# A two-layer attention and feed-forward kernel: mask as a product, all heads ahead of the experts, transposes joined, last block folded into the one before

## The chip, the cores and the metric

The kernel runs on one core of a Trainium2 chip. The metric is the device time of one execution in microseconds (us), the median of three runs.

## The reference

The input x is 2 sequences of 512 rows of 512 values. Two layers follow each other. Cut to what matters:

```python
xn = layernorm(x)                                        # layer 0
Q, K, V = xn_heads * sign(bv_q), * sign(bv_k), * sign(bv_v)   # 4 heads of 128
attn = where(causal, sigmoid(4 * Q @ K.T / sqrt(128)), 0)
s = attn @ V
g = silu(expert_w[argmax(gate)] @ xn + expert_b)         # 8 experts, one for each row
x = x + s * g
xn = layernorm(x)                                        # layer 1
q, k, v = rope(xn @ Wq.T), rope(xn @ Wk.T), xn @ Wv.T    # 32 heads, 8 key heads
p = softmax(where(|i - j| < 128, -inf, q @ k.T / sqrt(128)))
s = (p @ v) @ Wo.T
gate = softmax(xn @ W_gate.T); thr = sigmoid(xn @ W_thr + b_thr) / 8
w = relu-like(gate - thr), scaled to sum 1               # 8 weights for each row
z = xn @ W_base.T + b_base + 2 * sum_e w_e (xn @ A_e.T) @ B_e.T
out = x + s * silu(z)
```

In the real reference the attention of layer 1 and its windows run within each sequence of 512.

## The kernel before

Rows lie in 8 tiles of 128 (NT = 8), 4 tiles for each sequence (TB = 4). Each product of two f32 matrices is made of three matmuls on high and low halves in fp32r (mm3, L64: lines 66, 67, 68 of every row below). ScalarE (ACT) copies the high half out of PSUM, VectorE (DVE) or GpSimd (POOL) subtracts it to get the low half. Every wait between engines is written out by hand as a semaphore count, and each engine runs its own list in order. SyncE (SP) issues nearly all transfers in order.

**Block A** (L241) is layer 0 and the norm of layer 1. After the first norm, TensorE (PE) makes gate logits and the scores of head 0; DVE picks each row's expert (gate, L710; routing, L727), POOL scatters the rows to 15 slots in DRAM (L466), ordered by expert. Eight (sequence, head) pairs are worked in a software pipeline: the scores of head n+1, the outputs of head n, the turned output of head n-1. On DVE split_weights (L690) multiplies the diagonal 128x128 blocks of the sigmoids by the triangle (L694), then copies the high halves (L700) and subtracts (L703). On ACT sigmoids (L544) fills the one buffer af. Six heads (EARLY, L54) run ahead of the 15 expert tiles, two (tail) behind them. POOL makes query rows (query_rows, L438) and the low halves of the values (value_low, L449, both sequences ahead of the scatter). Each expert tile loads 1 MB of weights through a ring of four 1 MB slots; its result is stored to DRAM (L392) through two buffers. Behind the experts POOL gathers the rows back (L487), DVE forms x + s*g for tiles 0 to 3 (add_residual, L811), POOL and DVE for tiles 4 to 7, in pieces of 256 columns (READY, L55). The second norm takes tiles 0 to 3 (statistics, scales), then 4 to 7; its low halves (norm1.low, L834) all come behind both. PE turns tiles 4 to 7 after the first projection (L968 to L974).

**Block B** (L977) is the attention of layer 1: 8 key heads times 2 sequences are 16 pairs, each pair 4 stages (i = 0 to 3) of 128 query rows and 4 heads, in 4 turns, three of them in a loop. In a stage (turn, L1477) PE issues: scores of heads 0 to 2 of the next stage; the first half of the filler (FILLERS, L1030: the projections of the next pair, two full ones in stages 0 and 1, a half at each place in 2 and 3); scores of head 3, which waits until head 0's exponential has been taken from the same bank; values; the second filler; transposes of the next stage's weights, chunks 0 and 1, 8 of 128x128 (turn_weights, L1445), which wait for pr_first and pr_last; the output projection, 12 matmuls of 512; transposes of chunk 2, 4 of them. The chunks go through two banks (turned_bank, L1064). On DVE a stage is: maxima 0, 1, 2; inverses; maximum 3; the first rope of the stage (rope, L1297: cosine product L1302, two sine products L1304), in stages 0 and 1 alone; inverses; norm_last (L1332), which gives pr_last; out_low; the second rope (stages 0 to 2); turned_low (L1340) of chunks 0 and 1; accumulate (L1352); turned_low of chunk 2. The rope sum is POOL's (L1144). In the last pair 8 small products (small_product, L1432) fill the two places, two to a stage. FFN_SPLITS (L1097) sets where the weights of layer 1's feed-forward are split.

**Block C** (L1517) starts when all engines have ended block B. It loads the biases and x1 back from DRAM, works out the gate on 8 tiles at once (16 short DVE steps, three table loads on ACT: Sigmoid, Exp, Silu), makes 8 base products of 12 matmuls and 8 low-rank products of 3, with one lone transpose (L1634) ahead of each, adds and stores.

Of the kernel before, what the change touches and what calls it, by code (L numbers as in the profile page):

```python
# [20 lines left out]
ACT = mybir.ActivationFunctionType  # L21
# [24 lines left out]
SMALL_PAD = 256  # L46
HIDDEN = -3.0e38
# [6 lines left out]
EARLY = 6  # L54
READY = (EARLY - H0) * P  # L55
LO_AT = 32

# [49 lines left out]
def program(nc, A):  # L107
    with ExitStack() as outer:
# [18 lines left out]
        block_b(nc, A, sem, sb, PS, ident, xT, kept)  # L127
        block_c(nc, A, sem, sb, PS, ident, xT, kept, x1_rows, x1_stored)
# [112 lines left out]
def block_a(nc, A, sem, sb, PS, ident, xT, kept, spills, x1_rows, x1_stored):  # L241

    x_slots, expert_out = spills
    with ExitStack() as ctx:
# [21 lines left out]
        sT = [sb(ctx, f"sT{i}", [P, T]) for i in range(2)]  # L266

# [40 lines left out]
        bind_rows, bind_turned, bind_ready, eb_ready = (sem(n) for n in ("bind_rows", "bind_turned", "bind_ready", "eb_ready"))  # L308
        eb_hi, eb_blank = sem("eb_hi"), sem("eb_blank")
# [31 lines left out]
        LAST_ODD, LAST_EVEN = SLOT_TILES - 2, SLOT_TILES - 1  # L341
# [9 lines left out]
        def q_of(n):  # L351

            return q[n % 2] if n < EARLY else q[(n - EARLY + 1) % 2]

        def xf_of(n):

            return xf[n % TB] if n < EARLY else xf[2 + (n - EARLY) % 2]

        def late_ready(t):

            return (x1_late, t - TB + 1) if t < TB + 2 else (x1_pool, t - 1)
# [72 lines left out]
        def _(pool):  # L434
# [3 lines left out]
            def query_rows(n):  # L438
# [3 lines left out]
                if EARLY > n >= TB:  # L442
                    pool.wait_ge(q_ready, n - TB + 1)
                elif n >= EARLY:
                    pool.wait_ge(q_ready, EARLY if n < EARLY + 2 else n - 1)
# [14 lines left out]
            value_low(1)  # L460
# [7 lines left out]
            for n in range(TB, EARLY):  # L468
                query_rows(n)
# [5 lines left out]
            for n in range(EARLY, min(EARLY + 2, NH)):  # L475
                query_rows(n)

            for n in range(EARLY + 2, NH):
                query_rows(n)

            pool.wait_ge(y_stored[0], 16 * ((SLOT_TILES + 1) // 2))
            pool.wait_ge(y_stored[1], 16 * (SLOT_TILES // 2))
            pool.wait_ge(o_full, TB)
            for t in range(NT):
                if t == TB + 2:
                    pool.wait_ge(q_ready, NH)
                pool.indirect_dma_start(yg[t], None, expert_out, bass.IndirectOffsetOnAxis(slot_i[:, t:t + 1], 0)  # L487
                                        ).then_inc(yg_in[t], 16)
            pool.wait_ge(s_done, EARLY)
            for t in range(TB, NT):  # L490
                pool.wait_ge(yg_in[t], 16)
                pool.tensor_tensor(y[:, t, 0:READY], y[:, t, 0:READY], xn[:, t, 0:READY], ALU.mult).then_inc(scaled, 1)
                pool.wait_ge(scaled, t - TB + 1)
                pool.wait_ge(x_in[t], 32)
                pool.tensor_tensor(x[:, t, 0:READY], x[:, t, 0:READY], y[:, t, 0:READY], ALU.add).then_inc(x1_pool, 1)
            pool.wait_ge(s_done, NH)
            for t in range(TB + 2, NT):
# [1228 lines left out]
```

## Time and profile before

| | us |
|---|---|
| median of 3 runs (1063.06 to 1064.47) | 1064.1 |
| the profiled execution, its own time | 1063.96 |
| its span, first to last instruction | 1062.2 |
| PE busy / weight loads | 979.7 / 824.4 |
| DVE, ACT, POOL busy | 784.5, 538.9, 478.6 |
| mean granted TensorE clock | 0.981 of 2.4 GHz |

The span lies 1.8 us below the execution's own time. Busy times overlap: a PE matmul is shown until its modelled end, so the distance between the starts of two matmuls says more than the duration of one. In timeline rows the first number is the start, the second the time covered, then engine, line, operation, output and inputs, shape, and how many instructions were merged (x8); in brackets how long the engine idled ahead of it and what ended that.

### The profile page before, as it was taken

How to read it: one execution, taken by the hardware profiler on the slowest of the kernel's cores; microseconds unless marked ns; L12 is line 12 of the kernel's file. 1: busy time of each engine (PE TensorE's matmuls, PEld its weight loads, DVE VectorE, ACT ScalarE, POOL GpSimd, SP SyncE). 2: the span in 40 equal slices, each digit the busy share in tenths (PEclk: the TensorE clock that was granted, in tenths of full speed). 3: DMA queues.
4: the chain of work that ended last, by engine and by line, in shares of the span. 5: the costliest groups of instructions: out<-in, count | busy, mean ns of one | idle time of the engine just before them, and what ended most of it. 6: DMA issues, size and time to landing. Idle time of an engine off the chain costs nothing. (4 is left out here: it accounts for less than half of the span.)

```text
span 1062.2 us, 16929 instructions
## 1 busy us (share of the span) xinstructions
PE 979.7 (92%) x4989; PEld 824.4 (78%) x4989; DVE 784.5 (74%) x1683; ACT 538.9 (51%) x1218; POOL 478.6 (45%) x468
## 2 busy tenths in 40 slices
PE   4688966799999999999999999999999999999986
PEld 3577645578888888888888878888888888888975
DVE  6779867677878686868787868787778777787535
ACT  4559843445454544454455444545545454545522
POOL 1723452655444463546353635463544354443304
PEclk9899996999999999999999999999999999999998
DMA  9328961211100111011000100110111010001032
GB/s 333 114 70 292 402 228 69 77 40 41 31 21 11 41 30 33 1 51 31 21 21 31 30 22 22 30 31 21 31 30 31 11 40 23 7 4 40 10 90 80
DMA packets 36503, 67.49 MB, mean 64 GB/s; under 512 B 4381, under 2 KB 5417, under 8 KB 36409
## 3 DMA queue, kind: packets, MB, share of 16 engines
q1 hardware_dynamic: 32400, 57.90, 16.8%
q0 software_dynamic: 1280, 4.20, 1.2%
q10 hardware_dynamic: 2728, 4.24, 1.1%
q8 instruction: 47, 0.77, 0.3%
q14 instruction: 48, 0.39, 0.1%
HBM read 52.16 MB, written 14.16 MB: 62 GB/s over the span
## 5 line engine op out<-in xcount | busy, mean ns | idle before, releaser
L1144 POOL TENSOR_TENSOR ropes<-ropes 128x512 f32<-128x512 f32 x80 | 104.5, 1306 | 232.8 <-DVE ropes L1304 232.8
L1219 ACT ACTIVATE pr<-PS,nmax 128x384 f32<-128x384 f32 x256 | 146.6, 580 | 120.7 <-DVE nmax L1319 120.6
L1231 ACT ACTIVATE pT_hi<-PS 128x512 fp32r<-128x512 f32 x192 | 107.1, 593 | 161.1 <-PE PS L1454 161.1
L1340 DVE TENSOR_TENSOR pT_lo<-PS,pT_hi 128x512 fp32r<-128x512 f32 x192 | 126.7, 688 | 56.4 <-ACT pT_hi L1231 54.9
L66 PE MATMUL PS<-xT_hi,wp_hi 128*128 128x512 f32 x384 | 151.4, 394 | 10.3 <-DVE ropes L1304 5.3
L68 PE MATMUL PS<-xT_hi,wp_lo 128*128 128x512 f32 x384 | 151.9, 396 | 0.0
L67 PE MATMUL PS<-xT_lo,wp_hi 128*128 128x512 f32 x384 | 151.9, 395 | 0.0
L1304 DVE TENSOR_TENSOR ropes<-PS,sin 64x512 f32<-64x512 f32 x160 | 110.2, 689 | 5.0
L1454 PE MATMUL PS<-ident,pr 128*128 128x128 f32 x768 | 106.1, 274 | 6.4 <-issue 5.3
L1454 PEld LDWEIGHTS PS<-ident,pr 128*128 128x128 f32 x768 | 88.5, 140 | 29.3 <-issue 18.0
L66 PE MATMUL PS<-wo_hi,oT_hi 128*128 128x512 f32 x256 | 105.6, 413 | 0.0
L1319 DVE CUSTOM_DVE_ANT_0 PS<-PS,both 128x384 f32<-128x384 f32 x128 | 68.9, 579 | 46.0 <-PE PS L68 43.5
L68 PE MATMUL PS<-wo_hi,oT_lo 128*128 128x512 f32 x256 | 100.7, 393 | 0.0
L67 PE MATMUL PS<-wo_lo,oT_hi 128*128 128x512 f32 x256 | 99.9, 390 | 0.0
L1151 POOL TENSOR_SCALAR pr<-pr,rinv 128x384 f32<-128x384 f32 x128 | 73.9, 592 | 51.1 <-DVE rinv L1326 51.1
L66 PE MATMUL PS<-kT_hi,qT_hi 128*128 128x384 f32 x256 | 92.5, 361 | 4.4 <-issue 2.7
L1139 POOL TENSOR_TENSOR wp_lo<-raw,wp_hi 128x512 fp32r<-128x512 f32 x46 | 59.1, 1300 | 76.4 <-ACT wp_hi L1194 76.4
L66 PEld LDWEIGHTS PS<-xT_hi,wp_hi 128*128 128x128 f32 x384 | 73.0, 190 | 25.1 <-DVE ropes L1304 6.2
L68 PE MATMUL PS<-kT_hi,qT_lo 128*128 128x384 f32 x256 | 86.4, 337 | 0.0
L67 PE MATMUL PS<-kT_lo,qT_hi 128*128 128x384 f32 x256 | 86.1, 336 | 0.0
L68 PEld LDWEIGHTS PS<-xT_hi,wp_lo 128*128 128x128 f32 x384 | 73.0, 190 | 15.5
L67 PEld LDWEIGHTS PS<-xT_lo,wp_hi 128*128 128x128 f32 x384 | 72.9, 190 | 13.7
(253 smaller groups left out, 2195.0 us busy)
## 6 DMA issues: line engine op xcount, KB each, us to landing
raw<-in_attn_w SPq DMA_DIRECT2D x80, 256.0 KB, 2.7
raw<-in_expert_w SPq DMA_DIRECT2D x32, 256.0 KB, 6.0
x<-in_expert_w SPq DMA_DIRECT2D x28, 256.0 KB, 6.1
x<-in_x SPq DMA_DIRECT2D x16, 256.0 KB, 5.1
x_slots<-y ACTq DMA_DIRECT2D x1, 3840.0 KB, 12.2
xn<-x_slots SPq DMA_DIRECT2D x15, 256.0 KB, 6.2
expert_out<-y SPq DMA_DIRECT2D x15, 256.0 KB, 6.6
x_spill<-x SPq DMA_DIRECT2D x8, 256.0 KB, 2.0
```

What stands on the lines that cost most here:

```text
L66: pe.matmul(out, w[0], m[0], start=start, stop=False)
L67: pe.matmul(out, w[0], m[1], start=False, stop=False)
L68: return pe.matmul(out, w[1], m[0], start=False, stop=stop)
L1139: pool.tensor_tensor(halves[1][:, :], raw[:, slot, :], f32(halves[0][:, :]), ALU.subtract).then_inc(wb_lo, 1)
L1144: pool.tensor_tensor(full[m % 2][:, :], full[m % 2][:, :], rot[m % 2][:, :], ALU.add).then_inc(roped, 1)
L1151: pool.tensor_scalar(pr[par][:, h, :], pr[par][:, h, :], rinv[par][:, h:h + 1], 1.0, ALU.mult, ALU.mult).then_inc(pr_first, 1)
L1219: act.activation(pr[par][:, h, :], PS[:, SC[h], 0:WIN], ACT.Exp, bias=nmax[par][:, h:h + 1], scale=-1.0, accum_out=rsum[par][:, h:h + 1]). ...
L1231: act.activation(pT[0][:, c, :], PS[:, bank, :], ACT.Copy).then_inc(pT_hi, 1)
L1304: dve.tensor_tensor(rot[m % 2][to:to + HALF, :], PS[at:at + HALF, PJ + j % 2, :], sin[to:to + HALF, :], ALU.mult).then_inc(rope_read, 1)
L1319: dve.tensor_tensor_reduce(PS[:, SC[h], 0:WIN], PS[:, SC[h], 0:WIN], mask(i), -SCALE, 3.0e38, ALU.add, ALU.min, nmax[par][:, h:h + 1]).the ...
L1340: dve.tensor_tensor(pT[1][:, c, :], PS[:, bank, :], f32(pT[0][:, c, :]), ALU.subtract).then_inc(pT_lo, 1)
L1454: ins = pe.transpose(PS[:, bank, h * P:(h + 1) * P], pr[par][:, h, c * P:(c + 1) * P], ident[:, :])
```

## The change

In words:

- **Mask.** Two tables are made once on DVE: unit (the identity) and ahead_of (0 where a key may be seen, -2^100 where not). Each of the four score banks of a head gets one more matmul of 128 columns. The sigmoid of what is masked is 0, and the DVE product by the triangle is gone.
- **Heads.** All 8 heads run ahead of the experts; tail, EARLY and READY are gone. POOL's value_low(1) moves behind the scatter and query_rows(4), all further query rows come ahead of the experts. Of the late residual tiles, 4 and 5 are whole on POOL and 6 and 7 whole on DVE, behind scales(0); norm1.low of tiles 0 to 3 comes ahead of the statistics of 4 to 7.
- **Transposes.** The 12 transposes of a stage are issued together ahead of the output projection, chunk order 2, 0, 1, into banks 3, 4 and 2; bank 2 also takes the scores of head 2, which so wait for chunk 2's low half.
- **Rope.** The first rope of a stage is cut in two: cosine where it was, sines behind norm_last.
- **Third block.** Block C is gone. Small products 0 to 3 go into the last stage of the last pair but one, 4 to 7 into stage 0 of the last pair, base products 0 and 1 into stage 1, the turned hidden rows, low-rank 0 to 2 and base 2 into stage 2, the rest into stage 3, ahead of the last output projection, which is made in two halves of 256 columns in two banks. The threshold's sigmoid is made from Exp. hw is two POOL products of 512 columns, hT two groups of four transposes. The split of the feed-forward weights is moved up by two or three stages. x1 comes back through three buffers.

The diff, cut to its core:

```diff
-            for n in range(TB, EARLY):
+            query_rows(TB)
+            value_low(1)
+            for n in range(TB + 1, NH):
                 query_rows(n)
...
-            pool.wait_ge(o_full, TB)
+            pool.wait_ge(o_full, NH)
+            pool.wait_ge(xg_turned, SLOT_TILES)
...
-            run_heads(range(EARLY))
+            run_heads(range(NH))
...
+            dve.tensor_scalar(ahead_of[:, :], tri[:, :], -1.0, FAR, ALU.add, ALU.mult).then_inc(masks_ready, 1)
+            dve.tensor_copy(unit[:, :], ident[:, :]).then_inc(masks_ready, 1)
...
-                step(dve.tensor_tensor(diag, diag, tri[:, :].unsqueeze(1).broadcast_to([P, TB, P]), ALU.mult))
...
             norm1.scales(dve, step, 0)
-            dve.wait_ge(s_done, NH)
-            for t in range(TB, TB + 2):
-                finish_late(t)
+            for t in range(TB + 2, NT):
+                add_late(t)
+            for t in range(TB):
+                norm1.low(dve, t)
             norm1.statistics(dve, step, 1, lambda t: dve.wait_ge(*late_ready(t)))
...
                     mm3(pe, PS[:, j, col0(j):], [v[:, h, keys] for v in xT],
-                        [v[:, col0(j):] for v in q_of(n)], True, True).then_inc(s_full, 1)
+                        [v[:, col0(j):] for v in q_of(n)], True, False)
+                    pe.wait_ge(masks_ready, 2)
+                    pe.matmul(PS[:, j, P * j:P * (j + 1)], unit[:, :], ahead_of[:, :], start=False, stop=True).then_inc(s_full, 1)
...
-        SC, TW, OB = (0, 1, 2, 0), 3, 7
+        SC, TW, OB = (0, 1, 2, 0), (3, 4, 2), 7
+        TURN_ORDER = (2, 0, 1)
...
-        FFN_SPLITS = {(2, 1): (0, 1), (2, 2): (2, 3), (3, 0): (4, 5), (3, 1): (6, 7), (3, 2): (8,)}
+        FFN_SPLITS = {(2, 0): (0, 1), (2, 1): (2, 3), (2, 2): (4, 5), (2, 3): (6, 7), (3, 0): (8,)}
+        FFN_ORDER = (0, 1, 2, 3, NT - 1, 4, 5, 6)
...
+            sp.wait_ge(v_turned, LAST_PAIR + 1)
+            sp.dma_start(bias, A["base_b"].partition_broadcast(P).rearrange("p o n -> p (o n)")).then_inc(bias_in, 16)
+            sp.wait_ge(x1_stored, 16 * NT)
+            sp.wait_ge(sb_full, GQ * TB * LAST_PAIR)
+            for n in range(X1_SLOTS):
+                load_x1(n)
...
                     if ra is not None:
-                        rope(gg, pp + 1, ra)
+                        rope_cos(gg, pp + 1, ra)
                     if stage_follows:
                         inverses(gg, *following(pp, i), 1)
                         norm_last(gg, *following(pp, i))
+                    if ra is not None:
+                        rope_sin(gg, pp + 1, ra)
+                    if ending and i == 2:
+                        for b in range(BATCH):
+                            hidden_low(b)
+                    if ending and i == TB - 1:
+                        add_bias(3)
+                        add_x1(0)
+                        add_bias(4)
+                        add_x1(1)
                     out_low(gg, pp, i)
...
+                    if ending and i == 1:
+                        adapt()
+                    if ending and i == 2:
+                        add_bias(0)
+                        add_bias(1)
+                        add_bias(2)
...
+                        add_x1(6)
+                        last_rows(0)
+                        add_x1(7)
+                        last_rows(1)
...
+                    if SC[h] == TW[2] and not (isinstance(s, int) and s == 0):
+                        pe.wait_ge(pT_lo, CHUNKS * (s - 1) + 1)
...
+            def base(n):
+                t = FFN_ORDER[n]
+                pe.wait_ge(wb_lo, WB0 + ATTN_TILES + 2 * KD)
+                if n < 2:
+                    pe.wait_ge(small_done, NT - 1 + n)
+                else:
+                    pe.wait_ge(z_ready, n - 1)
...
+            def low_rank(n):
+                b, at = FFN_ORDER[n] // TB, FFN_ORDER[n] % TB * P
+                pe.wait_ge(wb_lo, WB0 + ATTN_TILES + 2 * KD + 1)
+                pe.wait_ge(hT_lo, b + 1)
...
+            def turn_hidden(b):
+                pe.wait_ge(hw_ready, b + 1)
+                pe.wait_ge(pT_lo, CHUNKS * LAST_STAGE)
...
                     if stage_follows:
-                        turn_weights(gg, *following(pp, i), (0, 1))
+                        turn_weights(gg, *following(pp, i))
+                    if smalls:
+                        small_product(3)
                     out_project(gg, pp, i)
                     if i == TB - 1 and pair_follows:
                         turn_values(gg, pp + 1)
-                    if stage_follows:
-                        turn_weights(gg, *following(pp, i), (2,))
```

## Rows read from the trace of the kernel before

**Rows 1.** Windows: engine busy times, granted clock, DMA share, rate, two stretches

```profile
215.00:310.00 95.00, 94.33 (x478) 80.08 (x477) 73.51 (x161) 47.90 (x116) 49.94 (x49) 1.00 0.13 36
...
59.00:62.50 3.50, 3.36 (x13) 3.13 (x14) 3.34 (x10) 2.40 (x6) 0.00 (x0) 0.54 0.92 286
```

**Rows 2.** Timeline of PE in one stage 0 of block B

```profile
326.03 0.39 PE L68 MATMUL PS<-xT_hi,wp_lo 128*128 128x512 f32 x1
326.58 1.09 PE L1454 MATMUL PS<-ident,pr 128*128 128x128 f32 x8 [0.16 <-issue]
...
327.42 0.48 PE L66 MATMUL PS<-wo_hi,oT_hi 128*128 128x512 f32 x1
327.74 0.39 PE L67 MATMUL PS<-wo_lo,oT_hi 128*128 128x512 f32 x1
...
330.26 0.60 PE L1454 MATMUL PS<-ident,pr 128*128 128x128 f32 x4
330.61 0.42 PE L66 MATMUL PS<-kT_hi,qT_hi 128*128 128x384 f32 x1
```

**Rows 3.** Waits, 215 to 980 us: us in total, times, longest

```profile
PEld PS L1454 <- issue: 16.5, 30, 0.6
```

**Rows 4.** Timeline of DVE in the same stage

```profile
323.01 1.41 DVE L1304 TENSOR_TENSOR ropes<-PS,sin 64x512 f32<-64x512 f32 x2
...
324.65 1.69 DVE L1332 TENSOR_SCALAR pr<-pr,rinv 128x384 f32<-128x384 f32 x2
...
329.01 1.29 DVE L1340 TENSOR_TENSOR pT_lo<-PS,pT_hi 128x512 fp32r<-128x512 f32 x2
```

**Rows 5.** Timeline of weight loads: head 3 of a stage 3

```profile
358.70 0.19 PEld L66 LDWEIGHTS PS<-kT_hi,qT_hi 128*128 128x128 f32 x1 [0.19 <-ACT pr L1219]
```

**Rows 6.** Timeline of DVE and PE while the experts are chosen and in the heads

```profile
38.35 1.19 DVE L723 TENSOR_TENSOR oh<-oh,route 128x64 f32<-128x64 f32 x1
39.57 0.22 DVE L724 TENSOR_REDUCE m<-oh 128x8 f32<-128x64 f32 x1
...
54.74 4.54 DVE L703 TENSOR_TENSOR a_lo<-y,a_hi 128x512 fp32r<-128x512 f32 x4
...
59.87 0.68 DVE L694 TENSOR_TENSOR y<-y,tri 128x512 f32<-128x512 f32 x1
...
63.84 0.39 PE L66 MATMUL PS<-a_hi,xv_hi 128*128 128x512 f32 x1
...
68.09 0.39 PE L66 MATMUL PS<-a_hi,xv_hi 128*128 128x512 f32 x1
...
75.90 0.60 PE L932 MATMUL PS<-ident,xn 128*128 128x128 f32 x4
```

**Rows 7.** From the experts to block B: gathers, their landing, statistics, first transposes

```profile
146.30 1.18 POOL L487 DMA_INDIRECT xv_hi<-expert_out,slot_i  x1 [0.30 <-issue]
...
xv_hi<-expert_out,slot_i POOLq DMA_INDIRECT x4, 4.0
...
163.50 2.46 DVE L183 BATCH_NORM_STATS2 st<-x 128x6 f32<-128x512 f32 x4
...
214.65 0.66 PE L1454 MATMUL PS<-ident,pr 128*128 128x128 f32 x4 [0.97 <-DVE pT_lo L1340]
```

**Rows 8.** Waits of PE, 978 to 1056 us: us in total, times, longest

```profile
PE PS L1634 <- DVE hw L1600: 2.2, 1, 2.2
PE PS L66 <- DVE hT_lo L1608: 1.7, 2, 1.0
PE PS L66 <- PEq L987: 1.1, 1, 1.1
```

**Rows 9.** Timeline of PE and DVE in block C

```profile
1036.24 0.27 PE L1634 MATMUL PS<-ident,hw 128*128 128x128 f32 x1
...
1054.85 0.40 PE L68 MATMUL PS<-wo_hi,hT_lo 128*128 128x512 f32 x1
...
1056.24 3.42 DVE L1619 TENSOR_TENSOR x<-x,attn 128x512 f32<-128x512 f32 x3
```

More of the change, by code:

```diff
@@ L632, in _ @@
                 gate_out(j)
-            tail = range(EARLY, NH)
-            for n in tail[:2]:
-                query_high(n)
-            if tail:
-                sigmoids(EARLY)
             for c, (high_half, _) in enumerate(kept.wp):
@@ L801, in _ @@
                     select_bias(j + 2)
-            tail = range(EARLY, NH)
-            for n in tail[:2]:
-                query_low(n)
-            for n in tail:
-                if n + 1 in tail and n > EARLY:
-                    query_low(n + 1)
-                split_weights(n)
             def add_residual(t):
@@ L914, in _ @@
             count_tokens()
-            for n in range(EARLY):
-                if n + 1 < EARLY:
+            for n in range(NH):
+                if n + 1 < NH:
                     scores(n + 1)
@@ L1167, in turn @@
                         pool.tensor_tensor(halves[1], whole, f32(halves[0]), ALU.subtract).then_inc(wb_lo, 1)
+                    if in_last(pp, last) and i == 1:
+                        hidden_rows()
+                    if in_last(pp, last) and i == TB - 1:
+                        for n in range(ON_POOL):
+                            gate_rows(n)
             split_low(weight_tile(0, 0, FIRST_SPLIT))
@@ L1256, in turn @@
                         value_high(gg, pp + 1)
-                    if smalls:
-                        small_out(smalls[1])
+                    if ending and i == TB - 1:
+                        for n in range(5, NT):
+                            silu(n)
                     for tile in splits(gg, pp, i, last):
@@ L1453, in turn_weights @@
+            def turn_weights(gg, pp, i):
+                s, par = TB * (PP * gg + pp) + i, (TB * pp + i) % 2
+                pe.wait_ge(pr_first, 2 * s + 2)
+                pe.wait_ge(pr_last, 2 * s + 2)
+                if not (isinstance(s, int) and s == 0):
+                    pe.wait_ge(pT_lo, CHUNKS * s)
+                if isinstance(s, int) and s == LAST_STAGE:
+                    pe.wait_ge(hT_lo, BATCH)
+                for c in TURN_ORDER:
                     for h in range(GQ):
-                        ins = pe.transpose(PS[:, bank, h * P:(h + 1) * P], pr[par][:, h, c * P:(c + 1) * P], ident[:, :])
+                        ins = pe.transpose(PS[:, TW[c], h * P:(h + 1) * P], pr[par][:, h, c * P:(c + 1) * P], ident[:, :])
@@ L1461, in values @@
                 pe.wait_ge(wo_done, WD0 + s)
[L1462 to L1463 removed]
+                for n, c in enumerate(TURN_ORDER):
+                    pe.wait_ge(pT_lo, CHUNKS * s + n + 1)
                     tile = (i + 1 + c) % TB
[L1465 removed]
+                    ins = mm3(pe, PS[:, OB, :], [x[:, tile, :] for x in v], [x[:, c, :] for x in pT], n == 0, n == CHUNKS - 1)
                 ins.then_inc(pv_full, 1)
```

509 lines of the change are left out of this document (269 added, 240 removed).

## The prediction

> **What bounds the kernel now.** I read the table of stretches first. In block B, 72 % of the span, PE is busy 94.3 of 95 us, at the full clock of 2.4 GHz [rows 1]. There a matmul of 512 columns starts 0.23 us after the one before it, so whatever takes no PE time costs nothing, and only gaps between PE starts can be won. I then read PE's timeline for starts that lie further apart. In stages 0 and 1 of a pair the first transpose starts 0.55 us after the last projection matmul (326.03 to 326.58), 0.32 more than its 0.23 [rows 2]. The list of waits shows weight loads for these transposes held up 30 times [rows 3]: two stages in each of 15 pairs. The first matmul after any transposes is followed by the next at 0.32 instead of 0.23 (327.42, 327.74) [rows 2], once after the eight and again after the four. At both ends PE is not full: in block A it waits for DVE and the gathers, in block C for the gate's chain [rows 6 to 8].
>
> **Block B, the sines behind norm_last.** What holds the transposes is pr_last: norm_last runs from 324.65 to 326.34, behind sines of 1.41 us [rows 4]. With the sines behind it, it can end 1.4 us sooner, and the need is for 0.3. Gain 30 x 0.32 = 9.6. Who is later: POOL's rope sum, by norm_last's length, and out_low, which keeps its place in the sum of DVE's work and is needed only after 12 transposes.
>
> **Block B, transposes joined.** Four transposes take 0.35 us (330.26 to 330.61), 0.09 each, whether alone or joined [rows 2]; what goes is one of the two restarts, 0.09 in each of 63 stages: 5.4. New are two waits. PE's turn_weights wants all earlier low halves, and values has waited for those already: nothing. Scores of head 2 want chunk 2's low half, with the whole PE list behind them. DVE starts its first turned_low 2.75 us after the projection's end (326.26 to 329.01) and needs 0.65 for one [rows 4]: 3.4 us. Head 2 of the next stage comes after 12 transposes (1.15), the output projection (2.75), a restart and six matmuls of 384 columns (1.05): 5.0 us. Margin 1.6, so nothing. But head 3 in stage 3 already has its weight load released by head 0's exponential [rows 5]; DVE gets no earlier there, so what PE gains in that stage it waits away: 15 x 0.09 = 1.3 back. In all **B = -13.7**. Bounds: -3 (the gap stays, half of the restarts lost) and -16.
>
> **Block A, the heads.** Scores and outputs of a head take PE 4.25 us (63.84 to 68.09) and nothing waits [rows 6]. The mask adds four matmuls of 128 columns; no row shows one, so I take the 0.09 of a transpose of that width [rows 2], between 0.06 (a quarter of 0.23) and 0.13: 0.35 a head. The Trainium skill (TensorE: Matmul & The Clock Gate, Back-to-back issue gap) has 81 ns for such a matmul in a stream with weight loads; by it the 32 masks would take 2.6 us where my 0.09 makes 2.9. The DVE product that goes, 0.68 [rows 6], is off the path here: PE sets the pace. So all six heads get 0.35 longer (+2.1) and two more come in at 4.60 (+9.2). Against that, moving value_low(1) clears POOL out of the choice of experts: there one DVE product took 1.19 where the reduction of the same 64 columns behind it took 0.22 [rows 6]. The chain has three such and two milder ones: I estimate 2.6 us, and the first head also saves its 0.68: -3.3. The same POOL work, five products instead of two, now falls on heads 3 to 5. At 54.74 four subtractions took 4.54 us while POOL made two products, where 1280 columns at turned_low's rate need 1.6 [rows 4, 6]: 1.45 lost for each product of POOL. With 1 us of slack a head, for want of the triangle, I let the stall be what it was less 1.0. Heads: 2.1 + 9.2 - 3.3 - 1.0 = **+7.0**; the experts start at 75.90 + 7.0. Bounds +4 and +12.
>
> The experts stay as they are: 15 tiles, same transfers, same ring.
>
> **Block A, behind the experts.** Before, DVE turned to the residual only after the tail. Times from here are without the shift of 7.0. The fourth gather is issued at 146.30 and lands 4.0 later [rows 7], at 150.3; a product and a sum at 0.69 follow, so the statistics start at 151.8 instead of 163.50: **-11.7**. POOL now waits for all eight outputs ahead of the gathers, and those are long done. The products that stay are on POOL beside the statistics, and slow them by perhaps 1 us; norm1.low of tiles 0 to 3 no longer waits for the second statistics, which gives about that back; I take both as nothing. The tail's query rows, sigmoid table load and SP's order of stores change nothing here. Bounds -8 and -13. At the start of block B the four transposes that waited 0.97 us for a bank [rows 7] have a third bank: -0.9. **A = +7.0 - 11.7 - 0.9 = -5.6.**
>
> **Block C dissolved.** PE's waits there sum to 2.2 + 1.7 + 1.1 = 5.0 us [rows 8]; they go. Seven lone transposes of 0.27 become groups at 0.09 [rows 2, 9]: 1.2. The gate's DVE chain (16 steps) now lies under two base products of 2.75 us each, the biases and x1 come under the attention; SP's loads queue behind waits that are over by then, POOL's two products of 512 for hw must come between 13.5 and 15 us into stages 1 and 2. New waits, worked out stage by stage with the durations of this trace: turn_hidden 0.2 (hw); scores 3 in stage 2, with only 1 us of filler ahead, 0.5; low_rank(0) 1.3, as ACT's two hidden_high come behind exps(3) and DVE's low behind norm_last; base(2) 0.7, as add_bias(0) stands behind both lows and out_low. Together 2.7, and everything on PE is queued behind each. ACT's silu with its table load stands ahead of chunk 2's high half, which stage 3 needs only 7 us later: nothing. The end: before, from the last matmul (1054.85 + 0.23) to 1062.2, 7.1 us, with 2.5 of it from the last sum's end at 1059.66 [rows 9]. Now DVE has add_x1(6), half a tile, add_x1(7), half a tile; 2.6 of it lies behind PE's end, then the same 2.5: 5.1, so -2.0. **C = -5.0 - 1.2 + 2.7 - 2.0 = -5.5.** Bounds: +1 (stalls doubled, the clock falling) and -9. The clock is the risk here: after PE's wait ahead of 59.14 the stretch from 59.0 to 62.5 was granted 0.54 of full, so nearly all of it ran at 1.2 GHz [rows 1]: some 1.6 us lost each time. The moved splits cost ACT 0.6 and POOL 1.3 a tile, with POOL busy for half its time [rows 1].
>
> **Sum.** -5.6 - 13.7 - 5.5 = -24.8. The profiled execution took 1063.96, so 1039.2; the median of the runs is 0.1 above it: **1039.3**.
>
> **Rivals.**
>
> *The gap of stages 0 and 1 stays.* If pr_last wasn't what PE waited for, but pr_first or something of PE's own, B is -4.1 and the time 1048.9. For: the profile names no engine ("issue"). Against: the gap is there only where a rope stands ahead of norm_last, and norm_last ends 0.24 us before the transpose starts [rows 2, 4]. Chance 0.12.
>
> *POOL and DVE shut each other out in the heads.* Then each of eight POOL products costs DVE its 1.45: 11.6, less the 2.9 that was there and 4 of slack: +4.7, 1044.0. The Trainium skill (SBUF — State Buffer, SBUF: two separate sides) has such a rule: a DVE instruction with two SBUF inputs and a POOL one that reads SBUF hold their shared ports one at a time, in full. The row at 54.74 agrees as far as it goes. For: all those products now stand in a row behind the scatter. Against: half come late, when DVE is ahead. Chance 0.12.
>
> *The end stalls more.* The hidden rows' chain and the clock cost 5 more: 1044.3. Chance 0.14.
>
> *Cleaner than counted*: less stall at both ends, 1034. Chance 0.10.
>
> *Slower: bank 2.* The scores of head 2 wait for chunk 2 in every stage. It decides from where that low half comes 1.6 us later than now; to be slower than 1064 it must cost 24.7 / 63 = 0.39 us a stage beyond, so 2.0 us later. For: it is a new wait in the hottest place, and ACT's queue has out_high and rope copies about it. Against: ACT is half idle, and the start of turned_low is set by the rope ahead of it [rows 4], which doesn't move. Time 1066. Chance 0.05.
>
> *The change doesn't do what it says:* the mask's product makes DVE no faster where it counts. That is in the sum already.
>
> **How the numbers follow.** The forecast as summed has 0.45, the rest 0.02. 0.2 % (2.1 us) is about what a measurement of this kernel can tell from no change. Faster by more: all but the slower rival and the rest, 0.93; within: 0.02; slower: 0.05. The range takes in the cleaner case in part, the gap that stays, and the bounds of the terms taken together: 1031 to 1050.
>
> **What would show it.** PE's stages 0 and 1 get 0.4 us shorter (one restart and the gap), stage 2 0.1 at most, stage 3 not at all. No wait of PE for pT_lo in scores. The first expert transpose stands near 83, block B's first rope about 4.7 earlier than now. After the last small product PE has four waits of 0.2 to 1.3 us. I am wrong if PE's starts ahead of the transposes stay 0.5 apart, if heads take over 5 us, or if the gathers land later than 12 us after the last expert product.

## The result, and the profile after

The changed kernel takes **1053.19 us** (median of 3 runs, 1052.0 to 1053.8) where the one before takes 1064.1: ratio 0.990, 95 % interval 0.9875 to 0.992. The forecast was 1039.3 with a range of 1031 to 1050. So it is faster, as forecast, but by 10.9 us and not by 24.8. The profiled execution took 1053.19 us, its span is 1051.4; before it was 1063.96 and 1062.2, so spans can be laid beside spans: -10.8.

I read the changed profile by marks that both kernels have, and ask at each by how much it has moved.

| mark | before | after | moved | forecast |
|---|---|---|---|---|
| first transposes of the experts' rows | 75.90 | 91.10 | +15.2 | +7.0 |
| statistics of norm1, tiles 0 to 3 | 163.50 | 168.64 | +5.1 | -4.7 |
| first rope of block B | 187.81 | 195.34 | +7.5 | -4.7 |
| first transposes of a stage in block B | 225.11 | 231.20 | +6.1 | -5.6 |
| the first transposes of pair 15's last stage | 963.16 | 959.77 | -3.4 | -19.3 |
| end of the span | 1062.2 | 1051.4 | -10.8 | -24.8 |

Differences of neighbouring lines give the parts: heads +15.2, the experts and what lies behind them -10.1 up to the statistics, +2.4 from there to block B, its start -1.4, block B -9.5, the end -7.4. Block A is where the forecast is off most. The waits of PE in block A say where to look (total, times, longest):

```profile
PE PS L88 <- DVE x L782: 15.2, 1, 15.2
PE PS L66 <- DVE a_lo L678: 12.9, 3, 8.6
```

The first is the long wait behind the experts, which the gathers fill. The second is new in size: PE waited 8.6 us at one time for DVE's low halves of a head's weights. DVE's timeline at that place, with one of the four subtractions also shown by itself:

```profile
50.09 1.03 DVE L675 CAST a_hi<-y 128x512 fp32r<-128x512 f32 x4 [0.96 <-PE PS L68]
51.04 11.98 DVE L678 TENSOR_TENSOR a_lo<-y,a_hi 128x512 fp32r<-128x512 f32 x4
52.45 10.58 DVE L678 TENSOR_TENSOR a_lo<-y,a_hi 128x128 fp32r<-128x128 f32 x1
62.95 0.74 DVE L667 SCALAR_TENSOR_TENSOR q_lo<-y,qk,q_hi 128x512 fp32r<-128x512 f32 x1
64.02 1.03 DVE L675 CAST a_hi<-y 128x512 fp32r<-128x512 f32 x4 [0.33 <-PE PS L68]
64.97 1.69 DVE L678 TENSOR_TENSOR a_lo<-y,a_hi 128x512 fp32r<-128x512 f32 x4
```

And POOL's timeline beside it:

```profile
51.66 1.37 POOL L464 DMA_INDIRECT x_slots<-xn,slot_i  x1 [0.30 <-issue]
53.06 1.30 POOL L446 TENSOR_TENSOR y<-xT_hi,xT_lo 128x512 f32<-128x512 f32 x1
54.30 4.92 POOL L452 TENSOR_TENSOR xv_lo<-xn,xv_hi 128x512 fp32r<-128x512 f32 x4
59.18 3.69 POOL L446 TENSOR_TENSOR y<-xT_hi,xT_lo 128x512 f32<-128x512 f32 x3
```

Three subtractions take their usual time; the fourth, of 128 columns, is shown with 10.58 us and ends at 63.03. POOL's row of eight products runs from 53.06 to 62.87. So the smallest operation of the head ended just when the row did. The head behind shows 1.69 for the four again. In a second trace of the same kernel it is a cast of the same head that is held, and again the row that it waits for, 51.58 to 61.43:

```profile
51.52 10.79 DVE L675 CAST a_hi<-y 128x512 fp32r<-128x512 f32 x4 [2.13 <-PE PS L68]
```

The 8.6 us without a matmul also cost the clock (stretches: length, PE busy and count, the same of PEld, DVE, ACT, POOL, then the granted clock, DMA share, GB/s; 0.51 means that nearly all of the first ran at 1.2 instead of 2.4 GHz):

```profile
59.00:66.00 7.00, 2.92 (x11) 2.63 (x12) 6.67 (x8) 2.07 (x4) 3.88 (x4) 0.51 0.02 8
66.00:76.00 10.00, 10.00 (x60) 9.54 (x59) 4.64 (x14) 5.03 (x13) 0.00 (x0) 0.83 0.00 0
```

Behind the experts DVE and POOL meet once more. DVE's scales of norm1, operations of 4 columns, while POOL worked from 168.84 to 176.48 with no break over 0.1 us:

```profile
168.64 2.46 DVE L182 BATCH_NORM_STATS2 st<-x 128x6 f32<-128x512 f32 x4
...
171.55 1.17 DVE L190 TENSOR_SCALAR ve<-mv 128x4 f32<-128x4 f32 x1
...
173.21 0.85 DVE L204 TENSOR_TENSOR tmp<-rs 128x4 f32<-128x4 f32 x1
174.09 1.18 DVE L205 TENSOR_TENSOR tmp<-tmp,ve 128x4 f32<-128x4 f32 x1
175.31 1.19 DVE L206 TENSOR_SCALAR tmp<-tmp 128x4 f32<-128x4 f32 x1
176.54 0.16 DVE L207 TENSOR_TENSOR rs<-rs,tmp 128x4 f32<-128x4 f32 x1
```

Four of them take 0.7 to 1 us more than the 0.16 of the one that starts when POOL is done; the statistics take what they took before [rows 7]. POOL's products follow each other here too, but none of the four waits for more than the one that is running: they end at 172.72, 174.06, 175.27 and 176.50, and POOL's products at 172.71, 174.04, 175.26 and 176.48.

In block B, a stage 0 of PE, to be laid beside [rows 2]:

```profile
344.84 0.40 PE L68 MATMUL PS<-xT_hi,wp_lo 128*128 128x512 f32 x1
345.08 1.47 PE L1654 MATMUL PS<-ident,pr 128*128 128x128 f32 x12
346.31 0.48 PE L66 MATMUL PS<-wo_hi,oT_hi 128*128 128x512 f32 x1
346.62 0.40 PE L67 MATMUL PS<-wo_lo,oT_hi 128*128 128x512 f32 x1
```

The transposes start 0.24 behind the last projection: the gap of 0.32 is gone, as forecast. But twelve take 1.23 us, where eight and four took 0.84 and 0.35: 1.19.

At the end PE's waits of 5.0 us [rows 8] have become these, from 968 us on, as against 2.7 that I had allowed for:

```profile
PE PS L66 <- DVE wp_hi L1461: 1.2, 1, 1.2
PE PS L66 <- DVE g L1467: 0.2, 1, 0.2
PE PS L66 <- ACT pr L1251: 0.2, 1, 0.2
```

### The profile page after: what moved, and what is told of

Read it like the earlier page. It is cut to its first block, busy times and chain, and to the rows that moved or that the text cites. A ratio compares the mean times of both kernels' runs of the same rounds, so it can differ in the third digit from the quotient of the medians.

```text
span 1051.4 us, 16940 instructions
## 1 busy us (share of the span) xinstructions
PE 975.4 (93%) x5033; PEld 832.8 (79%) x5033; DVE 754.7 (72%) x1671; ACT 532.4 (51%) x1209; POOL 470.6 (45%) x460
## 4 chain that ended last, share of the span: by engine, by line
PE 77%; DVE 2%; issue 1%; DMA 0%; ACT 0%; SPq 0%; DVEq 0%
PE PS L66 23%; PE PS L68 23%; PE PS L67 23%; PE PS L1654 8%; PE PS L1586 1%; DMA raw<-in_attn_w 0%; DVE PS L1393 0%; ACT pr L1251 0%; DVE ropes L1378 0%; DVE qT_lo L1026 0%; DVE pr L1406 0%; DVE pT_lo L1414 0%; DVE attn L1476 0%; DVE v_lo L1384 0%; DVE ropes L1372 0%
## 5 line engine op out<-in xcount | busy, mean ns | idle before, releaser
L66 PE MATMUL PS<-wo_hi,oT_hi 128*128 128x512 f32 (+1 forms) x260 | 106.7, 410 | 0.0
L67 PE MATMUL PS<-wo_lo,oT_hi 128*128 128x512 f32 (+1 forms) x260 | 101.2, 389 | 0.0
L68 PE MATMUL PS<-wo_hi,oT_lo 128*128 128x512 f32 (+1 forms) x260 | 101.0, 388 | 0.0
L1654 PE MATMUL PS<-ident,pr 128*128 128x128 f32 x768 | 94.2, 272 | 1.3 <-DVE pr L1406 1.3
L66 PE MATMUL PS<-kT_hi,qT_hi 128*128 128x384 f32 x256 | 88.9, 347 | 2.6 <-DVE qT_lo L1026 1.3
```

The source lines that it names most:

```text
L66: pe.matmul(out, w[0], m[0], start=start, stop=False)
L67: pe.matmul(out, w[0], m[1], start=False, stop=False)
L68: return pe.matmul(out, w[1], m[0], start=False, stop=stop)
L1654: ins = pe.transpose(PS[:, TW[c], h * P:(h + 1) * P], pr[par][:, h, c * P:(c + 1) * P], ident[:, :])
```

## The experiments

**My theory after the result:** what the forecast missed in block A is the time in which POOL and DVE shut each other out, and its size goes by what DVE has ready while POOL works. Rivals: the mask products and PE's pace make the heads long; or each product of POOL costs DVE the same wherever it stands. For block B: the gap was worth its 9.6 us, and joining the transposes nothing. All ratios are to the kernel before, run beside it on the same chip; a ratio is known to about 0.002 either way, 2 us.

### POOL's products spread through the scatter

```
+            between = [(query_rows, 4), (value_low_tile, 4), (query_rows, 5), (value_low_tile, 5),
+                       (value_low_tile, 6), (value_low_tile, 7), (query_rows, 6), (query_rows, 7)]
-            for t in XN_ORDER:
+            for n, t in enumerate(XN_ORDER):
                 pool.indirect_dma_start(...)
+                between[n][0](between[n][1])
-            query_rows(TB)
-            value_low(1)
-            for n in range(TB + 1, NH):
-                query_rows(n)
```

> The changed kernel, with GpSimd's eight products of the heads (four of value_low(1), query_rows 4 to 7) no longer in one row behind the scatter: each stands behind one of the eight scatter DMAs. Theory, the row: in the changed kernel DVE's 128-column subtraction of head 2 began at 52.45 and ended at 63.0, when GpSimd's row of eight products (53.06 to 62.87) ended, and PE waited 8.6 us for it. If DVE gets its turn only where the row breaks, a DMA between two products lets it in, no subtraction of a_lo takes over 4 us, PE's wait falls to 1 to 2 us, the clock isn't lost there, the first transposes of the experts move from 91.1 to about 83, and the kernel takes 1053.2 - 8 = 1045 us (1043.5 to 1048). Rival, each product costs DVE its own 1.2 us wherever it stands: eight times that less the slack of 1.2 us in five heads, so 3 to 4 us remain lost and the time is 1049 to 1051. Rival, the longer heads (masks) were what cost: 1053, no change.

Measured: 1049.4 us, ratio 0.986 (0.983 to 0.990). The experts' first transposes stand at 89.36, so the heads gained only 1.7 of the 8 us. DVE's timeline while POOL made its products between 42 and 62 us, the last step of the routing and then groups of two heads:

```profile
41.49 2.25 DVE L730 CAST tile_i<-tile_e 128x7 uint32<-128x7 f32 x1
...
51.03 3.11 DVE L678 CAST a_hi<-y 128x512 fp32r<-128x512 f32 x4 [0.77 <-PE PS L68]
54.07 3.35 DVE L681 TENSOR_TENSOR a_lo<-y,a_hi 128x512 fp32r<-128x512 f32 x4
...
58.22 3.74 DVE L678 CAST a_hi<-y 128x512 fp32r<-128x512 f32 x4
```

The one great stall has gone, and in its place every group is longer: casts 3.1 and 3.7 instead of 1.0, subtractions 3.35 instead of 1.69. With the first head's (2.68 and 3.35) the excess adds up to 1.64 + 1.66 + 2.08 + 1.66 + 2.71 = 9.75 us, and the cast of 7 columns at 41.49 adds 2.08 (2.25 instead of 0.17): 11.8, somewhat more than the 10.3 that the eight products last. PE still waits 6.7 us at one time for a_lo, where I expected 1 to 2. My theory in the form "it is the row, and a break in it lets DVE in" has fallen as a cure: the breaks are used, but while DVE has work ready POOL's time is DVE's loss, in a row or apart, and by its time this run speaks for the rival with a price for each product. The casts, with one input, are held as well. (2.3 us of the 3.8 that were won came behind the heads: from the experts' first transposes to the statistics it took 75.2 us instead of 77.5. That stretch has the same code up to the gathers in all these kernels and took 75.2 to 77.8 in them, 75.9 in the second trace of the changed kernel itself, whose experts start at 92.38 instead of 91.10. So 1 to 2 us between the marks of two traces say nothing.)

### value_low(1) ahead of the scatter, as before the change

```
             query_rows(3)
+            value_low(1)
             pool.wait_ge(slot_ready, 1)
...
-            value_low(1)
```

> The changed kernel with value_low(1) ahead of the scatter again, as before the change; the row behind the scatter has four products instead of eight. Theory, the row: DVE's held subtraction ends with the row, four products (4.9 us) sooner, so PE's wait of 8.6 us falls to about 3.7 and the clock may be kept; against it the choice of experts gets its 2.6 us back. Sum -2.3 to -4: 1049 to 1051 us. Rival, each product costs DVE 1.2 us wherever it stands: nothing but the choice of experts changes, 1053 to 1055. Rival, the heads' pace is set by PE: as the second.

Measured: 1050.4 us, ratio 0.987 (0.984 to 0.990). The held subtraction is as long as the row that is left, 5.70 us for four products (POOL from 55.41 to 60.36, DVE from 54.81 to 60.51):

```profile
54.81 5.70 DVE L678 TENSOR_TENSOR a_lo<-y,a_hi 128x128 fp32r<-128x128 f32 x1
```

PE's longest wait for a_lo fell from 8.6 to 3.8, as expected to 0.1, and its wait for the choice of experts (chosen) rose from 1.4 to 4.0: these are the 2.6 us that the prediction gave to moving value_low(1) away. Both sizes are right; the move won 2.6 there and lost 4.9 here.

### The eight products on DVE

```
+            ahead_of_split = {1: (late_value_low, 4), 2: (late_value_low, 5), 3: (late_value_low, 7)}
+            behind_split = {0: (late_query_rows, 4), 1: (late_query_rows, 5), 2: (late_value_low, 6),
+                            3: (late_query_rows, 6), 4: (late_query_rows, 7)}
             for n in range(NH):
                 ...
+                (the product ahead)
                 split_weights(n)
+                (the product behind)
```

> The changed kernel with the eight products of the heads (value_low(1), query_rows 4 to 7) on DVE itself, one or two a head, and none on GpSimd. With GpSimd's products spread, 128x512 each, DVE's casts took 2.7 to 3.7 us for four instead of 1.0 and its subtractions 3.35 instead of 1.69: the spread products still took from DVE about 1.2 to 1.6 us each. On DVE such a product takes 0.68, 5.4 us for eight, and the heads leave DVE 0.6 to 1.4 us each. Theory (it is the shared time of the two engines that makes the heads late): nothing waits over 1 us, the heads run at 4.7 us each from the first on, the experts' first transposes come at about 82 instead of 91.1, and the time is 1053.2 - 9 = 1044 us (1042.5 to 1046). Rival, DVE is too full with them: four heads of 5.2 us instead of 4.7, 1046 to 1048. Rival, what is won ahead of the experts is waited away at them (rows not yet scattered, weights): 1050.

Measured: 1042.4 us, ratio 0.979 (0.9775 to 0.980). The experts start at 82.75. The forecast was 75.90 + 7.0 = 82.9. A head's DVE work, with one such product:

```profile
58.24 1.03 DVE L671 CAST a_hi<-y 128x512 fp32r<-128x512 f32 x4 [0.19 <-PE PS L68]
59.19 1.69 DVE L674 TENSOR_TENSOR a_lo<-y,a_hi 128x512 fp32r<-128x512 f32 x4
60.80 0.68 DVE L735 TENSOR_TENSOR y<-xT_hi,xT_lo 128x512 f32<-128x512 f32 x1
...
62.94 1.03 DVE L671 CAST a_hi<-y 128x512 fp32r<-128x512 f32 x4 [0.80 <-PE PS L68]
```

DVE waits for PE again, and from the third head on the casts are 4.70 apart. Giving DVE 5.4 us of work more made the kernel 10 us faster: the products cost 0.68 each on DVE and 1.25 on POOL, and POOL's were paid by DVE as well.

### POOL's products kept, but let go by DVE

```
+            def value_low_tile(t, after_low):
+                pool.wait_ge(q_ready, after_low + 1)
...
+            query_rows(4); scatter_two(0); value_low_tile(4, 2); scatter_two(2); value_low_tile(5, 3)
+            query_rows(5); scatter_two(4); value_low_tile(6, 4); value_low_tile(7, 4); scatter_two(6)
+            pool.wait_ge(q_ready, 6); query_rows(6)
+            pool.wait_ge(q_ready, 7); query_rows(7)
```

> The changed kernel with GpSimd's eight products still on GpSimd, but let go by DVE: each of value_low(1) behind the query_low of a head, two of query_rows too, that is where DVE next waits for PE (0.6 to 1.4 us a head), the scatter's DMAs two by two between them; no more than two in a row. Theory (a product costs DVE only what of its 1.25 us falls on an operation that DVE has ready, and a row costs its whole length at once): less is lost than with the products spread blindly (experts' first transposes at 89.4) and more than with DVE alone (82.75): about 85, and 1053.2 - 6 = 1047 us (1045 to 1049). Rival, it is the number of products that counts: as with the spread ones, 1049.4.

Measured: 1043.3 us, ratio 0.981 (0.979 to 0.9825), the experts' first transposes at 82.45: better than I expected, and as good as DVE alone. The same eight products on the same engine, but most of them are released by a query_low of DVE, behind which DVE waits for PE. The last two, and DVE's groups beside them:

```profile
62.13 1.28 POOL L446 TENSOR_TENSOR y<-xT_hi,xT_lo 128x512 f32<-128x512 f32 x1 [0.45 <-DVE q_lo L684]
66.64 1.28 POOL L446 TENSOR_TENSOR y<-xT_hi,xT_lo 128x512 f32<-128x512 f32 x1 [3.24 <-DVE q_lo L684]
```

```profile
62.66 1.63 DVE L692 CAST a_hi<-y 128x512 fp32r<-128x512 f32 x4 [0.62 <-PE PS L68]
...
67.37 1.45 DVE L692 CAST a_hi<-y 128x512 fp32r<-128x512 f32 x4 [0.80 <-PE PS L68]
```

A product here costs DVE 0.4 to 0.6 us (casts of 1.45 and 1.63 against 1.03), and the pairs of products in the two heads before cost 1.2 and 1.8 (casts of 2.19 and 2.82). In all that is 4.0 us, and 4.8 with an operation of the routing (0.97 instead of 0.17 at 41.07), instead of 11.8, and most of it lies in DVE's slack. In the pair at 56.45 two products follow each other at once; there a cast waited for the first (1.05 us) and the next cast for the second (1.45), so DVE did get its turn between them. Laid beside the spread kernel this tells the theories apart: the same number of products, in ones and twos, and 6.9 us between the experts' starts (89.36 and 82.45). The rival "each product costs the same wherever it stands" has fallen: it costs what DVE has ready under it.

### Another order behind the experts

```
-            for t in range(TB, TB + 2):
+            for t in range(TB, TB + 1):
                 (POOL makes x1 of tile t)
+            pool.wait_ge(norm1.hi_ready, 1)
             (POOL makes two low halves of weights)
...
-            for t in range(TB + 2, NT):
+            for t in range(TB + 1, NT):
                 add_late(t)
```

> The changed kernel with another order behind the experts: GpSimd makes x1 of tile 4 alone, DVE makes tile 5 with 6 and 7 behind norm1.scales(0), and GpSimd's two low halves of weights wait for the first high half of xT. In the changed kernel GpSimd worked without a break from the last gather on, and four operations of DVE with 4 columns (ve, tmp) took 0.85 to 1.18 us each instead of 0.16. Theory: they take 0.16 again, scales(0) ends 3 us sooner, two more products on DVE give 0.7 to 1.4 back, and the first projection and block B start 2 to 3 us sooner: 1050.2 to 1051.3 us. Rival, ACT and the clock set the pace there: 1052.5 to 1053.5. Rival, the low halves come too late for PE: 1053 to 1055.

Measured: 1048.6 us, ratio 0.985 (0.984 to 0.987). That is 4.6 us below the changed kernel as first measured and 3.3 below it as measured again (1051.9), more than the 2 to 3 that I expected. The same stretch of DVE as above:

```profile
171.35 0.17 DVE L190 TENSOR_SCALAR ve<-mv 128x4 f32<-128x4 f32 x1
...
172.00 0.16 DVE L204 TENSOR_TENSOR tmp<-rs 128x4 f32<-128x4 f32 x1
```

From the statistics to block B's first rope it takes 190.74 - 168.43 = 22.3 us instead of 26.7. Of these 4.4 us 3.7 are the four small operations; PE's waits for xn and xT behind the experts fell from 8.4 to 4.1. What POOL still does there lies beside the statistics, and costs them nothing. The run has two edits in one, POOL's tile moved to DVE and its low halves held back; it doesn't say what each is worth.

### Both mends: the eight products on DVE, and the other order

> Both edits at once. If they add up, 1053.2 - 9 - 2.5 = 1041.7 us (1040 to 1044), which is where the prediction's terms would have put the kernel but for block B's restarts.

Measured: **1038.8 us** (1036.6 to 1040.8), ratio 0.976 (0.974 to 0.977), 1.4 % below the changed kernel and the fastest that I ran. Block B's first rope is at 180.28, 7.5 us earlier than before the change, where the prediction had 4.7.

### Block B, the two parts by themselves

The kernel before with the sines alone moved:

```
                     if ra is not None:
                         rope(gg, pp + 1, ra)          (the cosine product only)
                     if stage_follows:
                         inverses(gg, *following(pp, i), 1)
                         norm_last(gg, *following(pp, i))
+                    if ra is not None:
+                        rope_sin(gg, pp + 1, ra)
```

> The kernel before with one part of the change alone: in block B the two sine products of the first rope of a stage stand behind norm_last. The prediction's term: the 0.32 us by which the first transposes of stages 0 and 1 start late goes, 30 times, -9.6 us: ratio 0.991, 1054.5 us. The rival that the gap stays (pr_first or something of PE's own): ratio 1.000. A third: if the trace of the changed kernel misleads and joined transposes are needed too, half of it, ratio 0.995.

Measured: 1055.0 us, ratio 0.991 (0.988 to 0.994). One line of [rows 3], weight loads of the transposes held up 30 times, is gone from the list of waits, and the ratio is the one that the term gave.

The edit does more than change the order, though. In the kernel before, norm_last met POOL's rope sum, and its two products took 1.69 us [rows 4]; with the sines behind it they take 0.75, because POOL waits for the sines. First POOL before the change, then DVE in this run:

```profile
324.50 1.29 POOL L1144 TENSOR_TENSOR ropes<-ropes 128x512 f32<-128x512 f32 x1 [2.44 <-DVE ropes L1304]
```

```profile
322.43 0.75 DVE L1336 TENSOR_SCALAR pr<-pr,rinv 128x384 f32<-128x384 f32 x2
```

So the same shutting out of POOL and DVE stood behind this gap: by these numbers norm_last would have ended 0.94 us sooner without it, enough for a need of 0.3, even behind the sines. No run moves one without the other.

The changed kernel with the transposes apart again:

```
                     if stage_follows:
-                        turn_weights(gg, *following(pp, i))
+                        turn_weights(gg, *following(pp, i), (0, 1))
                     out_project(gg, pp, i)
                     ...
+                    if stage_follows:
+                        turn_weights(gg, *following(pp, i), (2,))
```

> The changed kernel with the third group of four transposes of a stage behind the output projection again, as before the change. The prediction's term: a second restart of 0.09 us in each of 63 stages comes back, +5.4 us less 1.3: 1057.3 us. What the changed trace suggests: twelve joined transposes last as long as eight and four, so nothing is saved by joining: 1053.2 within 1 us. If the joined order costs something (bank 2), it gets faster, 1051.

Measured: 1052.5 us, ratio 0.9885 (0.986 to 0.991), beside 0.9898 and 0.9886 of the changed kernel, measured twice. PE's timeline shows why joining saves nothing:

```profile
343.62 1.04 PE L1655 MATMUL PS<-ident,pr 128*128 128x128 f32 x8
344.41 0.48 PE L66 MATMUL PS<-wo_hi,oT_hi 128*128 128x512 f32 x1
344.73 0.39 PE L67 MATMUL PS<-wo_lo,oT_hi 128*128 128x512 f32 x1
...
347.26 0.60 PE L1655 MATMUL PS<-ident,pr 128*128 128x128 f32 x4
347.61 0.42 PE L66 MATMUL PS<-kT_hi,qT_hi 128*128 128x384 f32 x1
347.87 0.34 PE L67 MATMUL PS<-kT_lo,qT_hi 128*128 128x384 f32 x1
```

Apart: 0.79 + 0.35 us, and twice a matmul behind them that is followed 0.09 late. Joined: 1.23, and once 0.08. That is 1.32 and 1.31. The 0.09 is there, but a group of four takes 0.35 to the next start, where four more in a longer group add 0.44, 0.11 each. My reading is that the last transpose of a group is partly hidden by the matmul behind it; no run shows that by itself.

### The mask

Without any mask in the first block:

> The changed kernel without the causal mask of the first block: the 32 mask products on TensorE are left out and nothing stands in their place (masked keys count). It prices the masks: by the prediction 0.35 us a head where PE sets the pace (4.25 instead of 4.60), 2 to 2.8 us in all. By the pitch of 0.06 us in the changed trace 0.24 us a head, 1.3 us over the five heads that PE paces: 1052. Nothing at all if DVE sets the pace; the held subtraction of head 2 stays as it is.

Measured: 1049.8 us, ratio 0.987 (0.985 to 0.989). DVE's casts, one group a head, are 4.25 us apart:

```profile
71.58 1.03 DVE L675 CAST a_hi<-y 128x512 fp32r<-128x512 f32 x4 [1.19 <-PE PS L68]
75.83 1.03 DVE L675 CAST a_hi<-y 128x512 fp32r<-128x512 f32 x4 [0.95 <-PE PS L68]
```

With the masks they are 4.70 apart, so four masks cost 0.45 and not 0.35. In the changed kernel's timeline of PE one sees how:

```profile
77.59 0.22 PE L840 MATMUL PS<-ahead_of,unit 128*128 128x128 f32 x1
77.65 0.33 PE L66 MATMUL PS<-q_hi,xT_hi 128*128 128x256 f32 x1
77.81 0.28 PE L67 MATMUL PS<-q_lo,xT_hi 128*128 128x256 f32 x1
77.93 0.28 PE L68 MATMUL PS<-q_hi,xT_lo 128*128 128x256 f32 x1
```

The mask takes 0.06, a quarter of a matmul with 512 columns, and the matmul behind it is followed 0.16 later where 0.12 is its own pace: 0.10 to 0.11 in all.

The mask as DVE's product again, in the changed kernel and in the one with both mends, and the changed kernel once more:

```
-                    pe.matmul(PS[:, j, P * j:P * (j + 1)], unit[:, :], ahead_of[:, :], start=False, stop=True)
...
+                dve.wait_ge(sig_done, TB * (n + 1))
+                step(dve.tensor_tensor(diag, diag, tri[:, :].unsqueeze(1).broadcast_to([P, TB, P]), ALU.mult))
```

> The changed kernel with one part undone, the mask: DVE's product with the table instead of TensorE's. The kernel without any mask took 1049.8. With the product on DVE the four heads behind the held subtraction run at 4.25 us instead of 4.70 as there, the first three get up to 0.68 each more: 1050 to 1052 us. The prediction's term for this part was +2.8 us for 32 masks less 0.68 once, so undoing it gives -2.1 by it. If the DVE product costs as much as in the kernel before DVE set the pace (0.68 in every head), 1055.

> The kernel with both mends (the eight products on DVE, the other order behind the experts; 1038.8 us) and the causal mask as DVE's product with the table again, no mask product on TensorE. Without masks a head took PE 4.25 us, with them 4.70. In the heads that PE paces (four to five) the product of 0.68 fits into DVE's idle 1.4 us: -2.0. In the first heads DVE is full with rows and mask: four times 0.68 less what PE gives, +1 to +2. Theory: within 1 us of 1038.8. If the masks on TensorE are dear everywhere: 1036. If DVE's time counts more than I think: 1041.

> The changed kernel as it is, beside the others on the same chip: 1053.2 us, ratio 0.990 to the kernel before. It says how far the other ratios may be laid beside it.

Measured: 1052.2 us (ratio 0.989, 0.987 to 0.9915), 1039.2 (0.977, 0.975 to 0.9785) and 1051.9 (0.989, 0.987 to 0.9905). The mask's part of the change is worth nothing that can be measured, in either surrounding, within the 2 us of the intervals. The trace of the first shows the heads behind the held one 4.25 or 4.4 apart instead of 4.70; that TensorE's products give this back where DVE sets the pace is my reading.

## Why the prediction was wrong

The direction held, and so did most of the mechanisms; the sum missed by 14 us, over half of it at one step. By the prediction's own terms, forecast and measured:

| term | forecast | measured |
|---|---|---|
| heads | +7.0 | +15.2 |
| experts | 0 | +0.9 |
| behind the experts, to the statistics | -11.7 | -11.0 |
| statistics to block B | 0 | +2.4 |
| start of block B | -0.9 | -1.4 |
| block B | -13.7 | -9.5 |
| block C dissolved | -5.5 | -7.4 |
| sum | -24.8 | -10.8 |

**Heads, the step that failed:** "I let the stall be what it was less 1.0". The row at 54.74 [rows 6] was read as a price for each product, 1.45 us, and then not used: I counted five products instead of two for these heads (behind the scatter stand eight) and gave them no more than the two had cost. What that row shows is 2.85 us over the usual 1.69, about the length of POOL's whole row of two products, 2.5; with eight in a row the same reading gives 10, and 10.58 was measured for one operation. The other parts of this term were nearly right: the chain of choosing got 2.6 us shorter, as forecast, and the masks' 0.35 a head was 0.45. With the products on DVE the experts start at 82.75. My sum without the stall that it kept (2.85 less 1.0) would be 81.0, and the masks make 0.8 of what is missing; that 82.75 is near the forecast of 82.9 is in part luck.

**The rival** "POOL and DVE shut each other out in the heads" had the mechanism and 12 % of the chance. Its price for a product was near (11.8 and 10.3 us lost for eight, against 11.6), but it took off 4 us of slack in the heads. A row that strikes one head can use one head's slack only, and the restart at 1.2 GHz came on top: +8.2 over the forecast instead of +4.7. The Trainium skill (SBUF — State Buffer, SBUF: two separate sides) says that the lock lasts for the whole instruction of the engine that had it first; here DVE's subtraction of 128 columns was held through eight instructions of POOL, 53.06 to 62.87. As I read the rule, it would bound the wait of one operation by one product of 1.25 us. The four operations of 4 columns behind the experts agree with that; the held subtraction doesn't, and there the measurement decides.

**Behind the experts:** "slow them by perhaps 1 us; norm1.low ... gives about that back; I take both as nothing". It was the second meeting of the same kind: this stretch got 2.4 us longer than in the kernel before, and 4.4 us shorter again when mended.

**Block B:** the gap was 9.6 us, as forecast (the measured -9.5 and, by itself, the ratio 0.991). The restarts' 5.4 us (63 times 0.09 would even be 5.7) were not there. The step "what goes is one of the two restarts, 0.09" took 0.09 a transpose from a group of four and held it for twelve, where each takes 0.10. The reading of the gap left out that norm_last was itself held by POOL's rope sum, 1.69 us instead of 0.75. For the loss of 1.3 in head 3: weight loads waited for head 0's exponential for 6.7 us in all instead of 2.8 (5.2 with the sines alone moved), matmuls for 0.9; what that cost in time no run separates. PE's waits show none for bank 2.

**Block C:** the mechanism was right and the size near, -7.4 for -5.5: PE waited 1.6 us instead of the 2.7 allowed for, and from the end of PE's last matmul (1046.82 + 0.12) to the end of the span it is 4.5 us, 2.7 less than before where I had 2.0.

**The range** ended at 1050, with +12 as its upper bound for the heads, where 15.2 were measured. The forecast of 1039.3 is nearly what the kernel with both mends takes, 1038.8. That the two agree so closely is luck: against the forecast, its trace misses 5.3 us between block B's first rope and pair 15's last stage, and has 2.8 more ahead of that stretch and 1.9 more behind it.

## What to carry to other kernels

Ask of every product on POOL what DVE has ready while it runs; if DVE is on the critical path there, the product is paid in full, by DVE, and is cheaper on DVE itself (0.68 instead of 1.25 us). Where it must stay on POOL, let DVE's own progress release it, so that it falls where DVE waits for PE. Putting DMAs between the products was not enough: that brought the experts forward by 1.7 us, and letting DVE release them by 8.6. Before a price is read off a stalled instruction, look at what the other engine does until it ends: one slow row of a timeline can be the length of a queue, not a rate.

## What the runs showed of the hardware

- DVE's operations on SBUF alone are held while POOL works on SBUF, also casts and products with one tensor as input: casts of 128x512 (3.1 to 3.7 us for four instead of 1.0; in the kernel without masks one stands with 10.41), norm_last's product (0.4 us; two took 1.69 instead of 0.75) and operations of 4 columns (1.17 instead of 0.17). Not held were the batch-norm statistics (2.46 us for four beside two POOL products, as without), reductions (0.22 at 39.57 [rows 6], beside the four products below) and subtractions that read PSUM (2.48 us for four at 176.86 in the kernel with the other order, beside a POOL subtraction, as without).
- Beside POOL's indirect DMAs alone little is lost: four subtractions took 1.68 at 42.85, amid the scatter, and four casts up to 1.38 instead of 1.03 (second trace of the changed kernel, at 41.42). That the held subtraction of 128 columns stands from 52.45 on, 0.6 us ahead of the first product and under the last DMA of the scatter, I can't explain; it may be that POOL's times are only roughly right there.
- How long one operation is held differs. In the heads it waited for the whole row: 10.58 us for eight products, 5.70 for four, and in the kernel before 4.54 for a group that met two. Elsewhere it got its turn after one product, though the next followed at once: the operations of 4 columns behind the experts, the casts beside the pair at 56.45, and in the kernel before the product of 1.19 us [rows 6], amid these four, the same subtractions that stand in the row of eight after the change:

```profile
35.75 4.92 POOL L453 TENSOR_TENSOR xv_lo<-xn,xv_hi 128x512 fp32r<-128x512 f32 x4
```

- What decides between the two no run shows. The total is alike in both: DVE loses about the time that POOL works under what DVE has ready.
- A product of 128 columns between matmuls costs 0.06 us and makes the one behind it 0.04 to 0.05 slower (77.59 to 77.81).
